# Attention weights of the first layer read by VectorE from PSUM, with three banks for the sums

### What does this kernel compute?

```python
def gat_layer(x, src, dst, W, a_src, a_dst, bias, heads, out_ch):
    n = x.shape[0]
    xW = (x @ W).reshape(n, heads, out_ch)
    alpha_s = jnp.sum(xW * a_src, axis=-1)
    alpha_d = jnp.sum(xW * a_dst, axis=-1)
    e = jax.nn.leaky_relu(alpha_s[src] + alpha_d[dst], SLOPE)
    m = jax.ops.segment_max(e, dst, num_segments=n)
    w = jnp.exp(e - m[dst])
    z = jax.ops.segment_sum(w, dst, num_segments=n)
    alpha = w / z[dst]
    out = jax.ops.segment_sum(xW[src] * alpha[:, :, None], dst, num_segments=n)
    return out.reshape(n, heads * out_ch) + bias
...
h = jax.nn.elu(gat_layer(x, src, dst, W1, a_src1, a_dst1, b1, H, C))
return gat_layer(h, src, dst, W2, a_src2, a_dst2, b2, 1, F_DIM)
```

### Which lines change?

In layer 0 the transposed weights go to bank 6 instead of `ps_e`. VectorE's row products (`mul`) read them there, while ScalarE still copies them to `wgt` for its own products. The sums of layer 0 rotate over banks 3, 4 and 5 instead of 3 to 6. The transpose that writes bank 6 for the next batch waits until VectorE's products of all batches before it are done. Layers 1 and 2 keep their code.

```diff
--- before.py
+++ after.py
@@ -255,8 +255,14 @@
         AD, WT, QT, FAC = 0, 264, 352, 440
         ps_left, ps_right = ps_T[0:1, 256:256 + 8 * (B + 1)], ps_T[0:1, 352:352 + 8 * B]
         ps_col = ps_T[0:8 * B, 440:442]
-        ps_sum = ([bank[i] for i in (3, 4, 5, 6)], [bank[i] for i in (3, 4, 5, 6)], [bank[i] for i in (3, 4)])
+        ps_sum = ([bank[i] for i in (3, 4, 5)], [bank[i] for i in (3, 4, 5, 6)], [bank[i] for i in (3, 4)])
         ps_enc = bank[5]
+
+        def weight_bank(l, t):
+
+            if l == 0:
+                return bank[6][:, 0:HEADS[0] * B]
+            return ps_e[:, WT:WT + HEADS[l] * B]
         ps_hdst = [bank[i] for i in (6, 7)]
         ps_yT = [[bank[i] for i in two] for two in ((3, 4), (0, 7), (0, 7))]
         ps_y = [[bank[i] for i in two] for two in ((5, 6), (1, 2), (1, 2))]
@@ -821,7 +827,8 @@
                     need(dve, "w", l * K + t.k + 1)
                     n = V - 1 if SELF[l] else V
                     r = rows[:, t.u, s, 0:H * V].rearrange("p (h c) -> p h c", h=H)[:, :, 0:n]
-                    w = wgt[:, t.u, 0:H * B].rearrange("p (h s) -> p h s", h=H)[:, :, s:s + 1]
+                    w = weight_bank(l, t) if l == 0 else wgt[:, t.u, 0:H * B]
+                    w = w.rearrange("p (h s) -> p h s", h=H)[:, :, s:s + 1]
                     done(v.tensor_tensor(r, r, w.to_broadcast([P, H, n]), ALU.mult), "mulv")
 
                 def add(t, s, l=l, VV=VV):
@@ -1457,7 +1464,7 @@
                     if SELF[l]:
                         a.copy(rows[:, t.u, :, 0:H * V].rearrange("p s (h c) -> p h s c", h=H)[:, :, :, V - 1],
                                ps_e[:, QT:QT + H * B].rearrange("p (h s) -> p h s", h=H))
-                    done(a.copy(wgt[:, t.u, 0:H * B], ps_e[:, WT:WT + H * B]), "w")
+                    done(a.copy(wgt[:, t.u, 0:H * B], weight_bank(l, t)), "w")
 
                 def mul(t, s, l=l, H=H, V=V):
                     need(act, "w", l * K + t.k + 1)
@@ -1729,7 +1736,9 @@
                     need_apart(pe, ("exp", kk + 1), ("w", kk))
                     if l == 2 and 0 < t.k < K - 1:
                         need(pe, "sc1", kk + 2)
-                    m_ = m.transpose(ps_e[:, WT:WT + H * B], expT[0:H * B, 0, :], ident[0:H * B, 0:H * B])
+                    if l == 0:
+                        need(pe, "mulv", t.k * len(OWN[0]["V"]))
+                    m_ = m.transpose(weight_bank(l, t), expT[0:H * B, 0, :], ident[0:H * B, 0:H * B])
                     if SELF[l]:
                         need_apart(pe, ("mask", kk + 1))
                         m_ = m.transpose(ps_e[:, QT:QT + H * B], expT[0:H * B, 1, :], ident[0:H * B, 0:H * B])
```

### What does the profiler show before the change?

How to read it: one execution, slowest core, us unless ns; L and a number is a source line. 1 busy time by engine, 2 the same in 40 slices (tenths; PEclk the granted TensorE clock), 3 DMA queues, 4 the chain that set the end, 5 groups by cost and what they waited for, 6 DMA issues and landing times. The chain is left out here.

```text
span 2104.8 us, 43229 instructions
## 1 busy us (share of the span) xinstructions
PE 1644.1 (78%) x9241; PEld 1048.6 (50%) x9241; DVE 1580.0 (75%) x4409; ACT 1352.4 (64%) x5000; POOL 1512.0 (72%) x1649
## 2 busy tenths in 40 slices
PE   6377777788776667777878776689999999999984
PEld 5244444455444444444545444345555555556552
DVE  4567777777678556666666667878999999999997
ACT  3256666667675545454545556647888888888886
POOL 3667777777777577777777774667777777877773
PEclk9578888877887778888787798869999999999995
DMA  6655545545641344544455641344444544444431
GB/s 189 171 143 142 141 139 145 142 137 143 209 128 29 117 129 136 136 136 132 134 135 136 191 129 39 101 117 114 136 132 133 140 132 127 130 134 134 127 91 61
DMA packets 130635, 274.39 MB, mean 130 GB/s; under 512 B 39700, under 2 KB 65273, under 8 KB 130366
## 3 DMA queue, kind: packets, MB, share of 16 engines
q0 software_dynamic: 64128, 181.33, 31.8%
q1 hardware_dynamic: 61564, 86.45, 13.3%
q10 hardware_dynamic: 4699, 3.86, 0.7%
HBM read 255.00 MB, written 17.20 MB: 129 GB/s over the span
## 5 line engine op out<-in xcount | busy, mean ns | idle before, releaser
L1256 POOL DMA_INDIRECT rows<-table,index_all x1320 | 1289.4, 977 | 469.4 <-issue 365.2
L1744 PE MATMUL bank<-rows,onehot 128*128 128x264 f32 (+1 forms) x2640 | 961.8, 475 | 140.1 <-ACT rows L1467 80.6
L1467 ACT ACTIVATE rows<-rows,wgt 128x33 f32<-128x33 f32 (+2 forms) x3120 | 809.7, 344 | 1.2 <-issue 1.1
L836 DVE TENSOR_TENSOR sums<-sums,bank 128x264 f32 (+1 forms) x1320 | 555.4, 421 | 236.7 <-PE bank L1744 130.0
L1744 PEld LDWEIGHTS bank<-rows,onehot 128*128 128x128 f32 x2640 | 496.7, 221 | 298.9 <-issue 142.9
L1419 ACT CAST onehot<-bank 128x768 f32<-128x768 bf16 x240 | 174.5, 739 | 132.4 <-PE bank L1665 131.8
L1475 ACT ACTIVATE prod<-bank 128x512 f32<-128x512 f32 x240 | 134.3, 560 | 122.8 <-PE bank L1756 118.7
L1763 PE MATMUL bank<-late,onehotT 128*128 x1320 | 200.3, 289 | 0.4 <-DVE prod L845 0.4
L1426 ACT COPY scoreT<-bank 44x256 f32<-44x256 f32 (+2 forms) x120 | 39.4, 328 | 228.0 <-PE bank L1695 200.9
L845 DVE TENSOR_TENSOR prod<-prod,bank 128x512 f32<-128x512 f32 x240 | 151.7, 632 | 15.0 <-PE bank L1763 10.3
L1665 PE MATMUL bank<-identb,onehotT 128*128 128x128 bf16 x1320 | 146.1, 261 | 16.0 <-DVE onehotT L713 11.2
(11 more groups left out here) (204 smaller groups left out, 1755.4 us busy)
## 6 DMA issues: line engine op xcount, KB each, us to landing
locb<-loc_d SPq DMA_DIRECT2D x120, 352.0 KB, 3.9
rows<-table,index_all POOLq DMA_INDIRECT x1320
flags<-flags_d SPq DMA_DIRECT2D x508, 27.5 KB
table<-rows SPq DMA_DIRECT2D x25, 136.0 KB, 1.8
table<-rows SPq DMA_DIRECT2D x25, 134.0 KB, 2.5
late<-table SPq DMA_DIRECT2D x1, 3300.0 KB, 16.9
table<-rows SPq DMA_DIRECT2D x25, 129.5 KB, 2.2
late<-table SPq DMA_DIRECT2D x1, 3212.5 KB, 16.1
```

Of the source, the lines that this page charges most:

```text
L836: done(v.tensor_tensor(a, a, sum_bank(l, t, s)[:, 0:VV], ALU.add), "add")
L1256: g.indirect_dma_start(out=rows[:, t.u, s, 0:ROW[l]], out_offset=None, in_=table[l], in_offset=bass.IndirectOffsetOnAxis(ap=index_all[:, t ...
L1467: i = a.activation(r, r, ACT.Copy, scale=wgt[:, t.u, h * B + s:h * B + s + 1])
L1744: done(m.matmul(sum_bank(l, t, s)[:, 0:VV], onehot[:, t.u, s, :], rows[:, t.u, s, 0:VV], start=True, stop=True), "agg")
```

### What were the times without the change?

| | |
|---|---|
| median of 3 runs | 2106.97 us (2104.8 to 2111.98) |
| profiled execution, own time | 2106.64 us |
| its span | 2104.8 us |
| TensorE matmuls, busy | 1644.1 us (78%) |
| VectorE | 1580.0 us (75%) |
| ScalarE | 1352.4 us (64%) |
| GpSimd | 1512.0 us (72%) |
| granted TensorE clock, mean | 0.848 |

### What was predicted before the run?

GpSimd's gathers were taken to set the first layer's pace and stay the pace; gathers shortened by 0.2 us a batch save 8 us in 40 batches, with the new waits mostly absorbed by slack, giving 2099 us, range 2091 to 2109 us.

### What happened to the run time?

The kernel now needs 0.83% more time.

The changed kernel takes 2125.26 us (median of 10 runs, 2118.53 to 2131.57), the kernel before 2107.2 us beside it. The ratio is 1.0083, with a 95% interval of 1.0061 to 1.0104: 18 us slower. The forecast was 2099 us.

The account below looks back on a forecast made before the run.

Parts of the forecast that it names:

- GpSimd's gathers set the pace of layer 0 before: First layer: GpSimd issues eleven gathers a batch without a pause, and TensorE never holds them longer than 0.3 us.
- A product from SBUF and SBUF lengthens a gather that starts inside it, and one that reads PSUM doesn't: First layer: a gather starting 0.10 us into an SBUF product takes 1.14 us, one inside a PSUM-reading add 0.95 us.
- This is worth 8 us: First layer: about one product in three meets a gather's start, costing up to 0.19 us; 0.2 us a batch, 40 batches.
- The lost sums bank costs little: First-layer sums have a bank less, one of two new TensorE waits; with other engines also waiting, slack takes up most.
- The delay of the transpose is 0.8 us: The weights' transpose waits for the running batch's last product, about one add and one product after the mask, 0.8 us.
- Most of that delay is taken up by slack: VectorE waits 0.57 us a batch for gathered rows, ScalarE and TensorE wait as well, so GpSimd stays the pace.
- the strongest way to the other side: The 0.8 us falls whole into the TensorE, ScalarE, VectorE loop, exceeding slack by 0.2 us a batch: 2115 us; slower 0.12.

### Why was the prediction wrong?

It forecast 2099 us. The kernel took 2125.26 us, 0.83% more than before.

The main cause is the new wait ahead of the transpose of the weights. TensorE may overwrite the bank that VectorE reads only after VectorE's last row product of the running batch, and ScalarE's copy of the weights, which VectorE needs before its next reduction, comes behind that transpose. With this wait alone added to the kernel before, it took 2121.71 us (ratio to the kernel before 1.0076, 1.0051 to 1.0101). With the whole change and VectorE's last product of the batch issued two slots sooner, so that the wait was over in time, it took 2099.79 us (0.9969, 0.9955 to 0.9984).

Point by point:

- **GpSimd's gathers set the pace of layer 0 before: right.** TensorE held them for 0.3 us at most, and the kernel got faster once they were shortened and the wait cost nothing.
- **A product from SBUF and SBUF lengthens a gather that starts inside it, and one that reads PSUM doesn't: right.** In the trace before, 58 of the 440 gathers of layer 0 start while a row product runs, and average 1.07 us; after, 34 do, and average 0.95 us. Over all 440 the mean fell from 0.993 to 0.979 us. The Trainium skill, "SBUF — State Buffer", section "Who interferes with whom", says that a VectorE instruction with two SBUF inputs contends with a GpSimd instruction that reads SBUF, and that one with at most one SBUF input, outside the 2-port modes, does not; the trace agrees in direction (1.07 us against 0.95 us).
- **This is worth 8 us: right in size, where it can be collected.** The prediction let one row product in three meet the start of a gather; it was 58 of 160. These 58 gathers took 7.1 us more in all than at 0.947 us each, the median of a gather. With the product early the changed kernel gained 7 us on the kernel before (2099.79 against 2106.76), and layer 0 was 7.1 us shorter in the trace (652.3 against 659.4).
- **The lost sums bank costs little: right.** Three banks for the sums, with nothing else changed, took 2107.28 us (0.9997, 0.9977 to 1.0016).
- **The delay of the transpose is 0.8 us: 0.2 us too small.** Both transposes must be done before ScalarE copies, and the second started 0.05 us after the mask's end before, and 1.02 us after it in the changed kernel (medians of layer 0). ScalarE's copies ended 0.64 us and 1.66 us after it. So 1.0 us of delay went into the loop each batch; the 0.8 us ended with the product and left out the start of the first transpose behind it and that transpose itself.
- **Most of that delay is taken up by slack: wrong; this is the step that failed.** The prediction followed the delay from VectorE to TensorE and ScalarE and stopped there, with both engines idle in part. But ScalarE's copy releases VectorE's very next instruction, the reduction that opens the scores of the batch after next. So the delay came back to VectorE: its wait for the copy rose from 1.6 us to 29.2 us between 150 and 600 us. In that stretch pass some 31 batches (339 gathers by 11), so 0.95 us each. The slack was VectorE's wait for gathered rows, 18.1 us in 32 batches, 0.57 us each on average; it was not there in each batch, but came in 16 waits of up to 4.5 us. What exceeds it, 0.95 - 0.05 - 0.57 = 0.33 us in each of 40 batches, makes 13 us as an estimate; it leaves out VectorE's other waits, of which that for TensorE's sums rose from 53.6 to 59.8 us. Measured from the first gather of the layer to the last, it is 594.0 us against 579.5 us, 14.5 us more. The end of the layer adds to this: from the end of the last gather to the next work of GpSimd pass 15.8 us instead of 11.4 us. The prediction named this very course as the strongest way to the other side, but put it at 2115 us and the chance of a slower kernel at 0.12.
- **The loss is uneven over the layer.** In 150 to 300 us the changed kernel issues 110 gathers and the kernel before 117; in 300 to 450 us it is 115 and 116, in 450 to 600 us 116 and 118. In the first of these stretches VectorE also adds the bias to 19 blocks, 7.96 us of work, in the second to 6. In the kernel before that work cost nothing visible (117, then 116), but VectorE had the least slack there: it waited for gathered rows for only 1.9 us in the first stretch, and for 9.1 and 7.0 us in the other two. That the bias makes the difference was not tried by itself, and it can't be all: with the wait alone added to the kernel before, the three stretches had 113, 113 and 116 gathers.
- **The granted clock** was lower in layer 0 of the changed kernel (0.74, 0.77 and 0.76 of the full 2.4 GHz in those three stretches, against 0.84, 0.82 and 0.81; each is the mean of a stretch that runs partly at 1.2 and partly at 2.4 GHz). It isn't the cause by itself: in 300 to 450 us the changed kernel with the early product was granted 0.76 and issued 119 gathers, more than the 116 of before at 0.82. What the lower level costs shows in one batch: granted 0.50 of the full clock from 283.90 to 286.10 us, TensorE took 2.13 us for the four matrix products behind the transposes, and at the same place before, at the full clock, 1.16 us; it had idled for 2.14 us and for 1.10 us ahead of the transposes. With the product early these four also took 1.94 us in one batch, in a kernel that was faster. How much the lower clock adds to the 18 us was not measured.

The wait alone took 2121.71 us, 3.5 us less than the whole change. The intervals of the two ratios overlap, so whether the change has a second, small cost stays open.

### What carries over to other kernels?

When an operand moves from a copy to its source in PSUM, the reader takes over the source's release, and the next write waits for it. Follow that wait round until it comes back to the engine that it started from: slack of the engines between doesn't help if their result releases the first engine's next instruction. Try to issue the last read where its engine idles anyway: here one moved instruction a batch turned 18 us of loss into 7 us of gain.

### What did the runs show of the hardware?

A gather issued by GpSimd took 0.94 to 0.95 us undisturbed, and 1.14 us when it started 0.10 us into a row product of VectorE with both inputs in SBUF. The lengthening depends on where in the product the gather starts. In layer 0 of the kernel before, gathers that started 0.02, 0.10 and 0.20 us into a product of 0.42 us took up to 1.19, 1.14 and 1.04 us, and all eight that started 0.28 us into it or later took 0.94 or 0.95 us. The extra time is about 0.27 us less the distance, as if something in the gather, some 0.15 us after its start, waited for the end of the product; this reading is an estimate from these rows, and what it is in the gather was not tested. With the weights in PSUM, 32 of the 34 gathers that started inside a product took 0.94 or 0.95 us; the other two, which started 0.01 us into it, took 1.02 and 1.03 us.

A gather that is under way when such a product starts is not lengthened. Before, a product ran from 310.64 us inside a gather of 310.02 us, and that took 0.95 us:

```profile
310.02 0.95 POOL L1256 DMA_INDIRECT rows<-table,index_all  x1 [0.30 <-PE bank L1744]
```

```profile
310.64 0.42 DVE L825 TENSOR_TENSOR rows<-rows,wgt 128x260 f32<-128x260 f32 x1
```

What counts is thus how the two engines' starts fall together, and that differs from run to run. In the kernel before with the earlier product, a stretch of 14 gathers (250 to 267 us) took 0.94 or 0.95 us each with the products still read from SBUF, while the average between 150 and 600 us was 0.983 us. The Trainium skill, "PSUM — Partial Sum Buffer", section "PSUM bank collisions raise a hardware error", asks for semaphores by bank and quadrant (32 partitions), or more simply by bank, and not by address. The kernel's waits are made so: the reduction reads one part of bank 2 and waits, 1.02 us in one batch of the changed kernel, for ScalarE's copies, the first of which reads another part of that bank. No run here shows what happens without them.
